# A graph layer that scatters into two accumulators instead of one

**Profile.** One profiled execution on the slowest core, in us unless ns is written; L12 is line 12 of the kernel. 1 busy time (PEld: TensorE's weight loads), 2 busy tenths in 40 slices (PEclk: granted clock), 3 DMA queues, 4 the chain that ended last, 5 costly groups with the idle time before them and its releaser, 6 DMA issues.

```text
span 3374.0 us, 37092 instructions
## 1 busy us (share of the span) xinstructions
PE 2866.2 (85%) x11661; PEld 2001.5 (59%) x11661; DVE 2091.7 (62%) x3778; ACT 1015.5 (30%) x1649; POOL 1234.3 (37%) x945
## 2 busy tenths in 40 slices
PE   4687878777539999499999999999999999999998
PEld 2465555555326666266666666666666666666666
DVE  3689999899427777556555555555555565555552
ACT  1244444444312223122222222222222222222222
POOL 0267777777512233512222132222212322221221
PEclk7899989998869999699999999999999999999999
DMA  9333343333256665201110101111010111101000
GB/s 373 107 74 78 79 90 79 77 78 79 43 115 176 177 175 151 63 13 37 37 37 24 37 12 37 37 37 37 24 37 12 36 37 37 37 27 35 24 13 25
DMA packets 155025, 227.96 MB, mean 68 GB/s; under 512 B 53582, under 2 KB 53710, under 8 KB 154800
## 3 DMA queue, kind: packets, MB, share of 16 engines
q1 hardware_dynamic: 103472, 185.22, 19.0%
q0 software_dynamic: 51456, 41.69, 6.9%
HBM read 143.55 MB, written 83.06 MB: 67 GB/s over the span
## 4 chain that ended last, share of the span: by engine, by line
PE 49%; DVE 7%; issue 2%; ACT 0%; DVEq 0%
PE bank L110 12%; PE bank L111 11%; PE bank L112 11%; PE bank L1506 9%; PE bank L1498 3%; PE bank L1429 2%; PE bank L1490 1%; DVE gates L1713 1%; DVE w_v L1753 1%; PE bank L1480 1%; DVE place L1709 1%; DVE parts L1717 1%; DVE lowq L1682 0%; ACT lowq L1581 0%; DVE rest L1718 0%
## 5 line engine op out<-in xcount | busy, mean ns | idle before, releaser
L1398 POOL TENSOR_TENSOR halves<-hid,halves 128x500 fp32r<-128x500 f32 x160 | 200.6, 1254 | 937.0 <-ACT halves L1616 937.0
L1760 DVE TENSOR_TENSOR hid<-hid,bank 128x500 f32<-128x500 f32 x160 | 107.9, 675 | 435.0 <-PE bank L1490 435.0
L110 PE MATMUL bank<-w_lo,halves 128*125 128x512 f32 (+1 forms) x720 | 344.7, 479 | 0.0
L1616 ACT ACTIVATE halves<-hid 128x500 fp32r<-128x500 f32 x160 | 99.3, 621 | 707.5 <-DVE hid L1760 707.5
L1506 PE MATMUL bank<-kvp,qz 128*125 128x512 f32 x640 | 298.7, 610 | 6.5 <-DVE qz L1730 4.2
L110 PE MATMUL bank<-x_lo,w_hi 128*128 128x500 f32 (+1 forms) x720 | 296.2, 411 | 1.4 <-DVE x_lo L1675 1.4
L111 PE MATMUL bank<-x_hi,w_lo 128*128 128x500 f32 (+1 forms) x720 | 292.2, 406 | 0.0
L112 PE MATMUL bank<-x_hi,w_hi 128*128 128x500 f32 (+1 forms) x720 | 290.5, 403 | 0.0
L111 PE MATMUL bank<-w_hi,halves 128*125 128x512 f32 (+1 forms) x720 | 283.5, 394 | 0.0
L112 PE MATMUL bank<-w_hi,halves 128*125 128x512 f32 (+1 forms) x720 | 283.4, 394 | 0.0
L1728 DVE RECIPROCAL rden<-bank 128x500 f32<-128x500 f32 x80 | 262.6, 3283 | 31.0 <-PE bank L1498 31.0
(11 more groups left out here) (325 smaller groups left out, 6878.1 us busy)
## 6 DMA issues: line engine op xcount, KB each, us to landing
agg<-zeros SPq DMA_DIRECT2D x16, 1300.0 KB, 16.2
mean<-agg SPq DMA_DIRECT2D x20, 910.0 KB
xn<-in_x SPq DMA_DIRECT2D x20, 896.0 KB
u<-in_x SPq DMA_DIRECT2D x20, 896.0 KB
u_dram<-u SPq DMA_DIRECT2D x20, 896.0 KB
w_proj<-in_x SPq DMA_DIRECT2D x20, 896.0 KB
z<-u_dram SPq DMA_DIRECT2D x20, 896.0 KB
out<-z SPq DMA_DIRECT2D x20, 896.0 KB
```

The costliest lines, as they stand in the source:

```text
L110: pe.matmul(out, weights[0], moving[1], start=first, stop=False)
L1398: pool.tensor_tensor(gated_lo[0:rows, n % 2, :], whole, gated_hi[0:rows, n % 2, :].bitcast(F32), ALU.subtract).then_inc(s_gl, 1)
L1760: dve.tensor_tensor(hid[:, n % 2, :], hid[:, n % 2, :], bank[6][:, 0:G], ALU.mult).then_inc(s_hm, 1)
```

**Starting point.**

| what | value |
|---|---|
| median of 3 runs | 3380.24 us |
| the profiled execution, its span | 3375.76 us, 3374.0 us |
| busy over the span: TensorE, VectorE, ScalarE, GpSimd | 85%, 62%, 30%, 37% |
| chain that ended last: TensorE, VectorE | 49%, 7% |
| HBM read, written | 143.55 MB, 83.06 MB |

**Task.**

```python
xn = _layernorm(x, axis=-1)
# in the graph branch (h is the layer's input, here xn):
xb  = _batchnorm(h, norm1_g, norm1_b)              # statistics over all rows
agg = segment_sum(xb[src], dst, num_segments=N)    # gather by source, add by destination
deg = segment_sum(ones(E), dst, num_segments=N)
conv_out = relu((agg / maximum(deg, 1)[:, None]) @ W_conv + b_conv)
...                                                # + attention of 64 rows, batchnorm
# in the mixing branch, per head, all rows at once:
k_phi = elu(k @ proj_mat) + 1;  kv = k_phi^T v     # linear attention
# x = x + graph + mixing, then a bank of 2 x 8 routed experts and a shared one
```

**Modification.** Two accumulators `agg[0]` and `agg[1]`: even tiles scatter into one, odd tiles into the other, and each scatter waits only for the one before it in the same accumulator. ScalarE's queue zeroes the second at the start of the first pass. Whether an edge repeats an earlier destination of its tile is computed for all 80 tiles in the preparation, in 5 batches of 16 tiles (`duplicates`), so VectorE loses `repeats`, `destinations` and `sources` in the first pass; GpSimd copies the 4 columns of a group instead. The fused weights are computed first in the preparation, with two buffers, and their weights are loaded first. The conv pass loads both accumulators, two groups ahead (into two extra buffers, `w_proj` and `w_conv`), and GpSimd adds them (`both`).

```diff
-    agg = [nc.dram_tensor(f"agg{k}", ...).ap() for k in range(1)]
+    agg = [nc.dram_tensor(f"agg{k}", ...).ap() for k in range(2)]
...
 # preparation, sync engine: order of the loads
+                    sp.dma_start(w_qk[:, :, :], qkv[:, :, 0:2 * D]).then_inc(s_wqk, 16)
+                    (src and dst)
                     sp.dma_start(x64[:, :], a["x"][0:ATT_ROWS, :]).then_inc(s_att_in, 16)
...
-                    sp.dma_start(w_qk[:, :, :], qkv[:, :, 0:2 * D]).then_inc(s_wqk, 16)
...
 # preparation, TensorE: ahead of the attention; the loop at its end goes
+                    turn_weights(0)
+                    pe.wait_ge(s_bd, 16 * 8)
+                    for n in range(8):
+                        if n < 7:
+                            turn_weights(n + 1)
+                        pe.wait_ge(s_turned, n + 1)
+                        wait(pe, s_fcopy, n - 1)
+                        for c in range(KC):
+                            m = pe.matmul(bank[6 + n % 2][:, c * P:c * P + P], turned[n % 2][:, c * P:c * P + P],
+                                          proj_bd[:, n % 4, :], start=True, stop=True)
+                        m.then_inc(s_fused, 1)
...
 # preparation, VectorE: three batches while TensorE works on the attention, two after it
+                    def duplicates(starts):
+                        for n in starts:
+                            wide = [R, BATCH, R]
+                            ch.link(dve.tensor_tensor(match[0:R, :, :], dst_rows[0:R, n * R:(n + BATCH) * R].rearrange("p (t e) -> p t e", t=BATCH),
+                                                      dst_f[0:R, n:n + BATCH, None].broadcast_to(wide), ALU.is_equal))
+                            ch.link(dve.tensor_tensor(earlier[0:R, :, :], match[0:R, :, :],
+                                                      before[0:R, None, :].broadcast_to(wide), ALU.mult))
+                            ch.link(dve.tensor_reduce(repeat[0:R, n:n + BATCH], earlier[0:R, :, :], AX.X, ALU.max))
...
+                    ch.link(dve.tensor_tensor(repeat[0:R, :], repeat[0:R, :], spare[0:R, :], ALU.mult))
+                    dve.tensor_tensor(dst_all[0:R, :], repeat[0:R, :], dst_f[0:R, :], ALU.add)
...
 # first pass, GpSimd
+                    def destinations(s, par):
+                        for k in range(2):
+                            wait(pool, s_scat[k], 16 * 2 * (s - 1) if not isinstance(s, int) or s >= 2 else 0)
+                        pool.tensor_copy(dst_now[par][0:R, :], dst_all[0:R, bass.ds(s * C, C)]).then_inc(s_dest, 1)
...
-                        wait(pool, s_scat, (s * C + c) * 16)
+                        wait(pool, s_scat[k], (s * 2 + c // 2) * 16)
                         settle(pool, s_past_pool)
                         pool.indirect_dma_start(
-                            out=agg[0], in_=sums[0:R, c, :], in_offset=None, compute_op=ALU.add,
+                            out=agg[k], in_=sums[0:R, c, :], in_offset=None, compute_op=ALU.add,
...
 # first pass, ScalarE, ahead of its stream
+                    for k in range(ZERO_DMAS):
+                        act.dma_start(agg_z[k], zeros[:, :, :].broadcast_to([P, 5, AGG_W])).then_inc(s_zeroed[1], 16)
...
 # first pass, VectorE
                             if live(s):
+                                phi_min(s, j)
                                 same_rows(ch, s, par, j)
-                                phi_min(s, j)
-                                ch.join()
-                                repeats(ch, par, j)
                                 phi_sum(s, j)
...
-                                sources(s + 1, 1 - par)
...
-                                    destinations(ch, s, par)
...
 # conv pass, sync engine and GpSimd
                         dma_rows(sp, mean[par][0:R], agg_g[0][s], s_agg[par])
+                        dma_rows(sp, mean_b[par][0:R], agg_g[1][s][:, :, 0:D], s_agg[par])
+                        dma_rows(sp, count_b[par][0:R], agg_g[1][s][:, :, D:AGG_W], s_agg[par])
...
+                    def both(s, par, half, which):
+                        pool.wait_ge(s_agg[par], 96 * (half + 1))
+                        for c in which:
+                            pool.tensor_tensor(mean[par][0:R, c, D:AGG_W], mean[par][0:R, c, D:AGG_W], count_b[par][0:R, c, :], ALU.add)
+                            pool.tensor_tensor(mean[par][0:R, c, 0:D], mean[par][0:R, c, 0:D], mean_b[par][0:R, c, :],
+                                               ALU.add).then_inc(s_both, 1)
```

More of the change, by code:

```diff
@@ L131, in gps_layer_kernel @@
     out_g = out.rearrange("(s c p) d -> s p c d", c=C, p=R)
-    agg = [nc.dram_tensor(f"agg{k}", [AGG_ROWS, AGG_W], F32, kind="Internal").ap() for k in range(1)]
+    agg = [nc.dram_tensor(f"agg{k}", [AGG_ROWS, AGG_W], F32, kind="Internal").ap() for k in range(2)]
     agg_g = [k[0:N, :].rearrange("(s c p) d -> s p c d", c=C, p=R) for k in agg]
@@ L174, in gps_layer_kernel @@
         dst_f = sb(first, "dst_f", [P, NT])
-        spare = sb(first, "spare", [P, NT])
+        dst_all = sb(first, "dst_all", [P, NT], I32)
         dst_rows = sb(first, "dst_rows", [P, E], I32)
-        before = sb(first, "before", [P, R])
         zeros = sb(first, "zeros", [P, 1, AGG_W])
@@ L188, in gps_layer_kernel @@
             node_no = sb(st, "node_no", [P, 1])
+            before = sb(st, "before", [P, R], BF16)
+            repeat = sb(st, "repeat", [P, NT])
+            spare = sb(st, "spare", [P, NT])
             g_w = [sb(st, f"g_w{n}", [P, KC, D]) for n in "qkvo"]
@@ L193, in gps_layer_kernel @@
             proj_t = sb(st, "proj_t", [P, ATT_M])
+            BATCH = 16
+            halves_of_w = w_qk[:, :, :].rearrange("p c n -> p (c n)").bitcast(BF16)
+            match, earlier = [halves_of_w[:, k * BATCH * R:(k + 1) * BATCH * R].rearrange("p (t e) -> p t e", t=BATCH)
+                              for k in range(2)]
             bn6 = sb(st, "bn6", [ATT_ROWS, 6])
@@ L200, in gps_layer_kernel @@
             qk_t = sb(st, "qk_t", [P, 2, KC, ATT_ROWS])
+            turned = [w_turned, qk_t[:, :, :, :].rearrange("p a c n -> p (a c n)")]
             feat = sb(st, "feat", [ATT_ROWS, 2, ATT_HEADS, ATT_M])
@@ L220, in gps_layer_kernel @@
             s_idx = sem("s_idx")
+            s_ident = sem("s_ident")
+            s_dup = sem("s_dup")
             s_att_in = sem("s_att_in")
@@ L238, in _ @@
                 def _(sp):
+                    qkv = a["L0_mix_w_qkv"].rearrange("(c p) n -> p c n", p=P)
+                    sp.dma_start(w_qk[:, :, :], qkv[:, :, 0:2 * D]).then_inc(s_wqk, 16)
+                    sp.dma_start(idx_in[:, 0, :], a["src"].rearrange("(t p) -> t p", p=R)).then_inc(s_idx, 16)
+                    sp.dma_start(idx_in[:, 1, :], a["dst"].rearrange("(t p) -> t p", p=R)).then_inc(s_idx, 16)
                     sp.dma_start(x64[:, :], a["x"][0:ATT_ROWS, :]).then_inc(s_att_in, 16)
@@ L244, in _ @@
                                      a["L0_gnn_proj"].rearrange("(c p) d -> p c d", p=P)).then_inc(s_att_in, 16)
-                    qkv = a["L0_mix_w_qkv"].rearrange("(c p) n -> p c n", p=P)
-                    sp.dma_start(w_qk[:, :, :], qkv[:, :, 0:2 * D]).then_inc(s_wqk, 16)
-                    sp.dma_start(idx_in[:, 0, :], a["src"].rearrange("(t p) -> t p", p=R)).then_inc(s_idx, 16)
-                    sp.dma_start(idx_in[:, 1, :], a["dst"].rearrange("(t p) -> t p", p=R)).then_inc(s_idx, 16)
                     every = a["dst"].rearrange("(a e) -> a e", a=1).broadcast_to([P, E])
@@ L263, in _ @@
                     ch.link(pool.memset(proj_bd[:, :, :], 0.0))
+                    ch.link(pool.memset(ident[:, :], 0.0))
+                    pool.affine_select(out=ident[:, :], in_=ident[:, :], compare_op=ALU.not_equal, fill=1.0,
+                                       base=0, pattern=[[-1, P]], channel_multiplier=1).then_inc(s_ident, 1)
                     for h in range(8):
@@ L268, in _ @@
                     pool.memset(zeros[:, :, :], 0.0).then_inc(s_zero, 1)
[L269 to L272, removed]
+                    ch.link(pool.memset(ones[:, :], 1.0))
                     ch.link(pool.affine_select(out=before[0:R, :], in_=ones[0:R, 0:R], compare_op=ALU.is_gt, fill=0.0,
@@ L279, in _ @@
                                       allow_small_or_imprecise_dtypes=True))
+                    pool.wait_ge(s_ident, 1)
                     ch.link(pool.tensor_copy(delta_sel[:, :], ident[0:ATT_ROWS, :]))
@@ L290, in _, with turn_weights @@
                 def _(pe):
+                    def turn_weights(n):
+                        wait(pe, s_turned, n - 1)
+                        for c in range(KC):
+                            t = pe.transpose(bank[4 + n % 2][:, c * P:c * P + P], w_qk[:, c, n * P:n * P + P], ident[:, :])
+                        t.then_inc(s_turn, 1)
+                    pe.wait_ge(s_ident, 1)
+                    pe.wait_ge(s_wqk, 16)
+                    turn_weights(0)
[5 more added lines that the diff above has]
```

(115 more changed lines are left out.)

**After the run.** Faster: a run takes 1.6% less time than it did.

The changed kernel takes 3324.72 us (3320.53 to 3327.64, 4 runs) against 3377.66 us before (4 runs): the ratio is 0.9842, with a 95% interval of 0.9825 to 0.9859. It is 53 us faster; 95 us were forecast, and the time lies inside the range given.

What follows compares the result with a forecast made beforehand. First pass bound by VectorE and one-at-a-time scatters at nearly the same rate, conv pass by TensorE. Groups -80, tail -30, preparation -8, costs +23 make -95 us: 3285 us, between 3230 and 3345, chance of faster 0.92.

Steps and rivals of the forecast that it cites:

- zeroing the second accumulator costs 3: Term of the forecast sum: zeroing the second accumulator adds 3 us, within the +23 us of added costs.
- Two limits of one length in the first pass: First pass: VectorE's work and one scatter's round trip run at nearly the same rate; halving either alone gives little.
- 181.38 busy of 200 us: First pass: VectorE's busy time, against 159.73 for TensorE and 145.81 for GpSimd, read as nearly the limiting rate.
- some of the removed wait would move to the next instruction: First pass, VectorE: the small destination product's 50.2 us is mostly waits for GpSimd, some moving to the next instruction.
- the 4 to 5 us that were forecast: First pass: a group of 37.8 us falls by 4 to 5 us, saving 80 us over 20 groups.
- The tail: End of the first pass: the last seven scatters, 66 us, lose about 30 us by going two at a time.
- the preparation: Before the first pass: fused weights leave the chain's end but delay the attention, duplicates come in; 8 us saved.
- the way to the conv pass: Start of the conv pass: 10 us more, with a second accumulator to load and add.
- that pass itself: Conv pass: 10 us more over the pass, from the second accumulator's load and GpSimd's additions.
- 0.88 was estimated: Conv pass: the second accumulator's load raises the DMA share from 0.64 to an estimated 0.88.
- GpSimd's additions slow VectorE: Conv pass: GpSimd's adding of the two accumulators slows VectorE, part of the 10 us more over the pass.
- at about 33 us: First pass: TensorE, GpSimd and the order between them then hold a group at about 33 us.

**Why the prediction was right in its direction and short in its size.**

**The measured outcome and its main cause.** The kernel became 53 us faster (3377.66 to 3324.72 us) because two scatters can be under way at once, together with the lighter VectorE: 68.2 us were saved between the first and the 73rd of the 80 scatters and 32.9 us in the tail of the last seven. With the scatters put back into one chain and all else of the change kept, the kernel took 3420.13 us, slower than before the change: both of these savings were gone. It became no faster because the second accumulator is zeroed by 16 transfers from ScalarE's queue, whose issue holds ScalarE for 50.91 us at the very start of the first pass. That costs some 40 us: with the same 16 transfers issued in two halves from the sync engine, between its loads, the kernel took 3286.14 us.

**The step that failed: "zeroing the second accumulator costs 3".** The prediction gave the term no working. As traffic alone it would have been near the mark: with the 16 transfers issued in two halves from the sync engine, they move during the first groups, and from ScalarE's first square root of the pass, which the first group's normalisation waits for, to the first scatter it takes 65.64 us; in the changed kernel, where all of them were issued before that root, it takes 65.62 us. What was left out is that the issuing engine is held. Issuing 16 transfers of 1300 KB took ScalarE 50.91 us and, with all 16 moved to it, the sync engine 55.90 us. The profile before already showed it: the first accumulator's 16 transfers held the sync engine for 56.25 us:

```profile
30.32 56.25 SPq L258 DMA_DIRECT2D agg<-zeros  x16
116.90 0.35 SPq L103 DMA_DIRECT2D xn<-in_x  x1
```

There the engine's next transfer was due only at 116.90 us, so it did not matter. The second accumulator's run on ScalarE stood ahead of that root, which came at 158.77 us, and TensorE stood idle for 57.92 us, where it had waited 14.93 us before. Moved whole to the sync engine the run stood ahead of the load of group 2, and the kernel took 3308.52 us: 16 of the 40 us came back, and some 24 were left. The Trainium skill, in "DMA: Bandwidth & Descriptors", section "Issuing engines are not separate DMA queues", calls the time that a sequencer takes to initiate a DMA "usually small relative to the DMA itself". For a single transfer the trace agrees: the shortest of the 16 issues took 0.465 us, against a median of 16.2 us from issue to landing. For the 16 in a row it does not: their issue took 50.91 us, nearly as long as the 21.3 MB take to move, an estimated 55 us at the 384 GB/s moved from 115 to 160 us (the last number of this row):

```profile
115.00:160.00 45.00, 0.00 (x0) 0.00 (x0) 3.40 (x14) 1.49 (x2) 0.00 (x0) 0.50 1.06 384
```

**Two limits of one length in the first pass: right for VectorE, half right for the scatters.** The prediction said that a scatter's round trip and VectorE's work ran at nearly the same rate, and that loosening either alone would give little. Between the first scatter and the 73rd, VectorE's relief alone gave 2 us of 692, as said. Two accumulators alone, with VectorE's work put back, gave 40.7 us of 692, and the 32.9 us of the tail besides: not little. Both together gave 68.2 us. So the chain of scatters set the pace of a group, at 38.5 us, and VectorE's work came next, at 36.2 us at the most, for the products put back took 2468 ns each where they had taken 296 ns.

**VectorE's busy time was read as work, and a part of it was waiting.** The prediction took 181.38 busy of 200 us for a limit. With one scatter at a time and a sixth fewer instructions in the window (339 against 401), VectorE was still busy 183.04 of 200 us. The time had moved into other instructions. A product of 8 elements per partition took 166 ns before the change, and takes 4031 ns in the changed kernel (300 to 700 us); a copy of 4 went from 1085 to 3692 ns. Before and after:

```profile
L790 DVE COPY row_stat<-st_mv 125x4 f32 x11 | 11.9, 1085 | 0.0
...
L95 DVE TENSOR_TENSOR st_tmp<-st_rstd 125x8 f32<-125x8 f32 x10 | 1.7, 166 | 0.3
```

```profile
L95 DVE TENSOR_TENSOR st_tmp<-st_rstd 125x8 f32<-125x8 f32 x12 | 48.4, 4031 | 0.4
L829 DVE COPY row_stat<-st_mv 125x4 f32 x11 | 40.6, 3692 | 0.0
```

In the timelines of the changed kernel such a product stands beside GpSimd's run of three large sums and differences, and ends with the last of them (455.07 and 455.04 us):

```profile
450.50 2.07 POOL L614 TENSOR_TENSOR xn_lo<-xn,xn_hi 125x512 fp32r<-125x512 f32 x1
451.07 4.00 DVE L95 TENSOR_TENSOR st_tmp<-st_rstd 125x8 f32<-125x8 f32 x1
451.75 2.08 POOL L624 TENSOR_TENSOR ks_acc<-ks_acc,ph 125x512 f32<-125x512 f32 x1
453.00 2.04 POOL L619 TENSOR_TENSOR ph_lo<-ph,ph_hi 125x512 fp32r<-125x512 f32 x1
```

The prediction did say that some of the removed wait would move to the next instruction. Between 60 and 860 us two removed lines of 83.6 us are gone, two others grew from 23.0 to 139.9 us, and the normalisation of x fell from 160.3 to 104.1 us. The group became 3.8 us shorter (38.5 to 34.7 us, the means of 18 groups), just under the 4 to 5 us that were forecast: the size came out nearly right although the busy time behind it was misread. The Trainium skill, in "SBUF — State Buffer", section "Who interferes with whom", says that VectorE and GpSimd share a port pair as an exclusive lock, and that a VectorE instruction with two SBUF inputs, or a copy in a two-port mode, contends for it with GpSimd. The rows agree: the slow ones are a product with two SBUF inputs (4031 ns) and a copy between SBUF tiles (3692 ns), while the sums with an input from PSUM kept their 692 ns. That the copy runs in such a mode is not shown by any row.

**The terms that held.** The tail fell by 32.9 us (30 said), the preparation by 9.4 (8 said), the way to the conv pass and that pass itself grew by 12.3 and 7.8 (10 and 10 said). In the preparation VectorE's last instruction, which the fused weights had held until 116.3 us, ends at 106.2 us, now as the last of the work on duplicates. The growth ahead of the conv pass lies in the chain from the loads to the first degree, which waits for GpSimd's additions now and waited for a load before:

```profile
994.12 0.17 DVE L1126 TENSOR_SCALAR deg<-mean 125x4 f32<-125x4 f32 x1 [6.89 <-DMA mean<-agg]
```

```profile
935.26 0.17 DVE L1184 TENSOR_SCALAR deg<-mean 125x4 f32<-125x4 f32 x1 [17.00 <-POOL mean L1098]
```

Behind the last scatter this is 42.1 us before the change and 53.9 us after it. In 200 us of the conv pass the DMA share rose from 0.64 to 0.92 (0.88 was estimated), and VectorE's busy time from 143.05 to 180.26 us for the same 285 instructions, as the prediction's "GpSimd's additions slow VectorE" had it, while TensorE was busy 194.22 and 190.59 us. Which part of the pass's 7.8 us is the load and which GpSimd's additions was not tried.

**What stays open.** What holds a group at 34.7 us now. The prediction named TensorE, GpSimd and the order between them, at about 33 us; they are busy 170.72 and 162.63 of 200 us, VectorE 179.15, so none for the whole of it. GpSimd no longer waits for a scatter's DMA in the loop, and no run here takes the next limit away.

**What to carry to other kernels.**

When a change adds a large run of transfers, price not only their bytes but the engine that issues them: look in the trace for how long such an issue held its queue, and ask what stands behind it there; spread it between the things that this engine must do next. Before taking work off an engine that looks full, see which of its short instructions take microseconds: here such time was a wait for another engine, and it moved to other instructions when they went. A chain of one-at-a-time transfers shows as equal spacing both in the loop and in the tail where little else runs (here 9.5 and 9.4 us); breaking it gave 40.7 us of 692 in the loop even with the busiest engine left as full as it was.

**What the runs showed that was not expected.**

Issuing 16 transfers of 1300 KB held an engine for about as long as they take to move (an estimated 55 us at the 384 GB/s measured): 50.91 us on ScalarE, 55.90 and 56.25 us on the sync engine. Eight at a time held it for 25.04 and 27.07 us. Why it is held so long no run shows.

The chain of scatters with one under way kept its pace to within 0.3% with and without the work taken from VectorE (692.2 and 690.2 us for 72 of them), and VectorE's busy time stayed at nearly the same share (181.38 and 183.04 of 200 us).
